# First steps of the second attention placed among the last products of the first expert layer

### What is the reference?

```python
x = jnp.ones((4, 256, 256))
# layer 0, experts: 64 experts of 32 columns, top 6 by sigmoid score, capacity 128 per
# expert, and a shared one of 64 columns; h = silu(x @ gate) * (x @ up) * weight; y = h @ w_down
x = _layernorm(x + y)
# layer 1, attention: 16 heads of 128
q = apply_rope(rmsnorm(x @ Wq + bq, qn_w), pos)        # Wq, Wlk, Wlv: (256, 2048)
k = apply_rope(rmsnorm(x @ Wlk + blk, kn_w), pos)
v = x @ Wlv + blv
w = softmax over groups of 4 tokens of (x @ Wcmp + bcmp)
entries = sum of w * x over each group                 # 64 compressed entries
ck, cv = entries @ Wk + bk, entries @ Wv + bv          # ck also normed and rotated
# each head attends to the top 8 entries and to a window of 128 tokens; @ Wo + bo; layernorm
```

### What was edited?

The second attention's first steps become a list of their own, which TensorE takes step by step between chunks of `down` of the second half; VectorE and GpSimd take theirs ahead of the norms of that half's tiles, ScalarE behind its last `silu`. The slots stay in the last part. Buffers of attention and cross attention get other places, and the biases are loaded in two portions: columns 0 to 1535 when 13 chunks of the second half are done, the rest, with `bo`, when all 17 are.

```diff
+def beside(steps, others):
+    for step in steps:
+        if step == "beside":
+            next(others, None)
+    rest(others)

 # ffn, tensor: down(b, t), in the loop over chunks c
+                if b and c and c % 4 == 0:
+                    if layer == 0 and t == 0 and c == 4:
+                        pe.wait_ge(h_ready, HB * FC)
+                    yield "beside"
 # ffn, vector
         for n in (2, 3, 4):
+            yield "beside"
             output(n)
 # ffn, gpsimd
         for n, (b, tile, tiles, _) in enumerate(pieces):
+            if b and tile == 0:
+                yield "beside"
 # ffn
-    def gates_used(sp):
-        sp.wait_ge(h_ready, HB * FC)
+    def gates_used(sp, chunks):
+        sp.wait_ge(h_ready, FC + chunks)

 # attn1, tensor (the same steps as before, now with a yield behind each)
+        def first_steps():
+            pe.wait_ge(g.d_loaded, g.d_loads * 16)
+            pe.wait_ge(*first_rows)
+            turn(before[0])
+            yield
+            pe.wait_ge(ring_out, 1)
+            entry_weights(0)
+            project(0, 0)
+            yield
+            pe.wait_ge(wl_in, 1)
+            project(0, 1)
+            yield
+            yield
+            pe.wait_ge(pj_out, 2)
+            entries(0)
+            yield
+            project(0, 2)
+            yield
+            turn(before[1])
+            yield
+            pe.wait_ge(cv_in, 1)
+            project(0, 3)
+            yield
+            turn(before[2])
+            yield
+            turn(before[3])
+            project(0, 4)
+            yield
+            turn(before[4])
+            yield
+            project(0, 5)
+            yield
+            turn(before[5])
 # attn1, vector: first steps, end
+            for u in (1, 2, 3):
+                norm_in(0, u)
+                unit_normed(0, u)
+                if u == 2:
+                    dve.wait_ge(g.d_bias_loaded[2], 16)
+                bias_in(0, u + 2)
+                if u == 2:
+                    yield
 # attn1, buffers (cut)
-    xT = w.f32(2, HC, S)
-    qT, kT, v = w.f32(2, HG, S), w.f32(2, HG, NC + S), w.f32(2, NT, HG * P)
+    w = Carve(g.rest)
+    kT, qT0, ent = w.f32(2, HG, NC + S), w.f32(HG, S), w.f32(HC, P)
+    w = Carve(g.work, 1536, 6144)
+    xT1, qT1, v1 = w.f32(HC, S), w.f32(HG, S), w.f32(NT, HG * P)
 # biases
-                sp.dma_start(dst, d["d_" + n].partition_broadcast(P)).then_inc(loaded, 16)
+                sp.dma_start(dst[:, 0:1536], d["d_" + n][0:1536].partition_broadcast(P)).then_inc(loaded, 16)
+        def load_attn1_rest(sp):
+            s = g.d_rest_loaded
+            for n, dst in zip("bq blk blv".split(), bias):
+                sp.dma_start(dst[:, 1536:2048], d["d_" + n][1536:2048].partition_broadcast(P)).then_inc(s, 16)
+            sp.dma_start(g.d_v[11], d["d_bo"].partition_broadcast(P)).then_inc(s, 16)

 # middle part
                     load_attn1(sp)
-                    gates_used(sp)
+                    gates_used(sp, 13)
                     load_attn1_rows(sp)
+                    gates_used(sp, FC)
+                    load_attn1_rest(sp)
 # tensor, and likewise vector
-                    ahead = c.tensor(pe)
+                    ahead, first = c.tensor(pe), d.tensor(pe)
                     b.tensor(pe, ahead)
-                    rest(ahead)
+                    beside(ahead, first)
 # scalar
                     rest(ahead)
+                    d.scalar(act)
 # gpsimd
-                    c.gpsimd(pool)
+                    for _ in c.gpsimd(pool):
+                        d.gpsimd(pool)
```

More of the change, by code:

```diff
@@ L773, in tensor @@
                 pe.wait_ge(down_loaded, 32)
-            down(b, 0)
+            yield from down(b, 0)
             if ahead:
                 turn_tokens(b + 1)
-            down(b, 1)
+            yield from down(b, 1)
             if ahead:
                 logits(b + 1)
-            down(b, 2)
+            yield from down(b, 2)
             if ahead and layer == 0:
                 positions(b + 1)
-            down(b, 3)
+            yield from down(b, 3)
     def scalar(act):
@@ L1003, in store @@
         sp.wait_ge(g.out_sent, 16 * len(pieces))
-    return Stage(tensor, scalar, vector, gpsimd), gates_used, store
+    return Stage(tensor, scalar, vector, gpsimd), gates_used, store, (room_free, 2)
 FP8_MAX = 448.0
@@ L1652, in fp8_step, with attn1 @@
     return nc.vector.tensor_scalar(m, m, FP8_LEAST, FP8_STEP, ALU.max, ALU.mult)
-def attn1(nc, g):
+def attn1(nc, g, first_rows):
     NH, HG, NC, RATIO = 16, 4, 64, 4
-    ps, w = g.ps, Carve(g.work)
+    ps = g.ps
     wq, wlk, wlv, wo, wck, wcv, wcmp = g.d_w
@@ L1672, in attn1 @@
     (ck_ready,) = g.sems("d_ck")
-    xT = w.f32(2, HC, S)
-    qs = w.f32(3, HG * P)
-    sq = w.f32(2, HG * P)
-    rot = w.f32(2, 2, HG * P // 2)
-    qT, kT, v = w.f32(2, HG, S), w.f32(2, HG, NC + S), w.f32(2, NT, HG * P)
+    w = Carve(g.work, 12288, 15072)
+    xT0, sq, rot = w.f32(HC, S), w.f32(2, HG * P), w.f32(2, 2, HG * P // 2)
+    crot, lmax = w.f32(2, P // 2), w.f32(NC)
+    w = Carve(g.work, 6144, 8192)
+    qs, r = w.f32(3, HG * P), w.f32(NT, H)
+    v0 = Carve(g.work, 512, 1536).f32(NT, HG * P)
+    w = Carve(g.rest)
+    kT, qT0, ent = w.f32(2, HG, NC + S), w.f32(HG, S), w.f32(HC, P)
+    w = Carve(g.work, 1536, 6144)
+    xT1, qT1, v1 = w.f32(HC, S), w.f32(HG, S), w.f32(NT, HG * P)
+    xT, qT, v = (xT0, xT1), (qT0, qT1), (v0, v1)
     pr = w.f32(2, 384)
@@ L1683, in attn1 @@
     spx, rep = sp2[:, :, 0, :], sp2[:, :, 1, :]
+    w = Carve(g.work, 8192, 12288)
     pTs = w.f32(2, 256)
     cx = w.f32(2, 2, S)
-    r = w.f32(NT, H)
     wl, xw = r[:, 0, :], r[:, 1, :]
-    lmax = w.f32(NC)
-    ent = w.f32(HC, P)
-    cks, csqr, crot = w.f32(P), w.f32(P), w.f32(2, P // 2)
     w = Carve(g.big, AT_D + 17152)
@@ L1693, in attn1 @@
     cvn = w.f32(P)
+    cks, csqr = w.f32(P), w.f32(P)
     nmx, rs = w.f32(2, 2), w.f32(2, 2)
@@ L1784, in rotate_unit, with tensor @@
                       (rope_q if kind == "q" else rope_k)[:, t, :], rot[:, i % 2], HG)
-    def tensor(pe, ahead):
+    def tensor(pe, ahead=None):
         def project(b, u):
@@ L1796, in project @@
             for c in range(HC):
-                last = nc.tensor.matmul(ps[:, PJ_BANK[u % 2], :], xT[:, b % 2, c, t * P:(t + 1) * P], wt[:, c, cols],
+                last = nc.tensor.matmul(ps[:, PJ_BANK[u % 2], :], xT[b % 2][:, c, t * P:(t + 1) * P], wt[:, c, cols],
                                         start=c == 0, stop=c == HC - 1)
@@ L1827, in entry_weights @@
             for c in range(HC):
-                last = nc.tensor.matmul(ps[:, PJ_BANK[1], 0:S], wcmp[:, c, :], xT[:, b % 2, c, :],
+                last = nc.tensor.matmul(ps[:, PJ_BANK[1], 0:S], wcmp[:, c, :], xT[b % 2][:, c, :],
                                         start=c == 0, stop=c == HC - 1)
@@ L1839, in entries @@
             last.then_inc(c_ps, 1)
[L1841 to L1859, removed]
+        def first_steps():
[31 more added lines that the diff above has]
+            turn(before[5])
+        if ahead is None:
+            return first_steps()
         def scores(b, n):
             h = head_of(n)
-            q, kk = qT[:, h // 4 % 2, h % 4, :], kT[:, h // 4 % 2, h % 4, :]
+            q, kk = qT[h // 4 % 2][:, h % 4, :], kT[:, h // 4 % 2, h % 4, :]
             if h % 4 == 0:
@@ L1889, in values @@
                 nc.tensor.matmul(out, cvp[:, i, :], pTs[:, m % 2, :], start=True, stop=False)
-                nc.tensor.matmul(out, v[:, h // 4 % 2, 0, cols], pT[:, h % 4, 0:S], start=False, stop=False)
-                last = nc.tensor.matmul(out[:, P:S], v[:, h // 4 % 2, 1, cols], pT[:, h % 4, S:384],
+                nc.tensor.matmul(out, v[h // 4 % 2][:, 0, cols], pT[:, h % 4, 0:S], start=False, stop=False)
+                last = nc.tensor.matmul(out[:, P:S], v[h // 4 % 2][:, 1, cols], pT[:, h % 4, S:384],
                                         start=False, stop=True)
@@ L1946, in tensor, with scalar @@
                 next(ahead)
-    def scalar(act, ahead):
+    def scalar(act, ahead=None):
         def squares(b, u):
@@ L1961, in turned @@
             if kind == "t":
-                ins = nc.scalar.activation(xT[:, b % 2].rearrange("p c s -> p (c s)"), bank, ACT.Copy)
+                ins = nc.scalar.activation(xT[b % 2].rearrange("p c s -> p (c s)"), bank, ACT.Copy)
             elif kind == "c":
@@ L1972, in turned @@
                 first = t * P + (0 if what == "q" else NC)
-                dst = (qT if what == "q" else kT)[:, k % 2, :, first:first + P]
+                dst = (qT[k % 2] if what == "q" else kT[:, k % 2])[:, :, first:first + P]
                 ins = nc.scalar.activation(dst, bank.rearrange("p (h s) -> p h s", h=HG), ACT.Copy,
@@ L2016, in heads, with first_steps @@
                                  ACT.Copy).then_inc(p_ready, 1)
[L2018 to L2028, removed]
+        def first_steps():
+            turned(before[0])
+            entry_exps(0)
```

(110 more changed lines are left out.)

### What did one profiled run look like?

One profiled execution on the slowest core, in us unless ns is written; L12 is line 12 of the kernel. 1 busy time (PEld: TensorE's weight loads), 2 busy tenths in 40 slices (PEclk: granted clock), 3 DMA queues, 4 the chain that ended last, 5 costly groups with the idle time before them and its releaser, 6 DMA issues. The chain is left out here.

```text
span 1692.0 us, 23637 instructions
## 1 busy us (share of the span) xinstructions
PE 1540.1 (91%) x7335; PEld 1121.8 (66%) x7370; DVE 1055.1 (62%) x2782; ACT 772.2 (46%) x1900; POOL 769.4 (45%) x903
## 2 busy tenths in 40 slices
PE   7999769999999999999995898989989998999998
PEld 6889557787777787647463465666656667854646
DVE  4798457777777776633414777876876776653331
ACT  3566357777777777411101444444444444321010
POOL 4986245656656665301013566655755752210101
PEclk9999979999999999999997999999999999999999
DMA  8444383322331330530021000000000015000000
GB/s 307 154 186 179 138 346 128 132 91 100 125 122 54 141 133 2 218 106 1 0 89 62 1 1 1 1 1 1 1 1 1 1 63 188 1 1 1 13 1 13
DMA packets 37773, 131.35 MB, mean 78 GB/s; under 512 B 6192, under 2 KB 22833, under 8 KB 24849
## 3 DMA queue, kind: packets, MB, share of 16 engines
q1 hardware_dynamic: 37648, 129.84, 20.4%
HBM read 107.81 MB, written 22.02 MB: 77 GB/s over the span
## 5 line engine op out<-in xcount | busy, mean ns | idle before, releaser
L126 POOL TENSOR_TENSOR x_and_work<-x_and_work 128x512 f32<-128x512 f32 (+1 forms) x22 | 23.7, 1076 | 404.7 <-DVE x_and_work L118 404.2
L1797 PE MATMUL ps<-big,x_and_work 128*128 128x512 f32 x384 | 190.2, 620 | 10.7 <-DVE big L2137 7.2
L808 ACT ACTIVATE x_and_work<-ps 128x512 f32<-128x512 f32 (+1 forms) x68 | 40.6, 597 | 235.7 <-PE ps L703 235.7
L1609 POOL TENSOR_TENSOR x_and_work<-x_and_work 128x512 f32<-128x512 bf16 x64 | 73.9, 1155 | 145.9 <-DVE x_and_work L1652 145.9
L924 DVE TENSOR_TENSOR x_and_work<-ps,x_and_work 128x512 f32<-128x512 f32 (+1 forms) x66 | 45.6, 691 | 137.7 <-PE ps L709 136.9
L1822 PE MATMUL ps<-consts,x_and_work 128*128 128x128 f32 x532 | 86.3, 286 | 47.7 <-POOL x_and_work L1779 18.9
L703 PE MATMUL ps<-x_and_work,side 128*128 128x512 f32 (+1 forms) x272 | 129.7, 599 | 0.0
L1220 PE MATMUL ps<-ring,xq 128*128 128x512 f32 x384 | 117.5, 437 | 12.6 <-issue 6.1
L709 PE MATMUL ps<-x_and_work,side 128*128 128x512 f32 (+1 forms) x272 | 127.8, 592 | 0.0
L738 PE MATMUL ps<-big,x_and_work 128*128 128x256 f32 (+1 forms) x544 | 123.8, 384 | 0.0
L1822 PEld LDWEIGHTS ps<-consts,x_and_work 128*128 128x128 f32 x532 | 62.8, 145 | 90.8 <-POOL x_and_work L1779 35.8
(11 more groups left out here) (325 smaller groups left out, 4085.2 us busy)
## 6 DMA issues: line engine op xcount, KB each, us to landing
ring<-blocks SPq DMA_DIRECT2D x48, 1024.0 KB, 5.0
blocks<-ring SPq DMA_DIRECT2D x20, 1024.0 KB, 3.9
wproj<-blocks SPq DMA_DIRECT2D x8, 1024.0 KB, 12.6
side<-in_f_wg SPq DMA_DIRECT2D x2, 2112.0 KB, 11.5
side<-in_f_wu SPq DMA_DIRECT2D x2, 2112.0 KB, 15.1
big<-in_b_wproj SPq DMA_DIRECT2D x1, 4096.0 KB, 29.0
big<-in_f_wd SPq DMA_DIRECT2D x2, 2048.0 KB, 16.6
big<-in_b_wq SPq DMA_DIRECT2D x1, 2048.0 KB, 12.6
```

The lines of the kernel that those rows point to most:

```text
L1609: nc.gpsimd.tensor_tensor(sp[:, pair % 2, :], ybf[:, pair % 2, :], mbf[:, pair % 2, :], ALU.add)
L1797: last = nc.tensor.matmul(ps[:, PJ_BANK[u % 2], :], xT[:, b % 2, c, t * P:(t + 1) * P], wt[:, c, cols], start=c == 0, stop=c == HC - 1)
```

### How long did it take before?

| what | value |
|---|---|
| median of 3 runs | 1704.25 us (1697.73 to 1704.32) |
| profiled execution, its own time | 1694.17 us |
| profiled execution, span | 1692.0 us |
| busy: PE, PEld | 1540.1 us (91%), 1121.8 us (66%) |
| busy: DVE, ACT, POOL | 1055.1 (62%), 772.2 (46%), 769.4 (45%) |
| mean granted TensorE clock | 0.973 |

### What did the forecast say?

A chain from engine to engine, not any one engine, was taken to bound the 35 us of first steps. -35 + 17 + 2 = -16, taken as -18 for the clock: 1686 us, 8 in 10 between 1675 and 1696.

### Faster or slower?

The kernel now needs 0.94% less time.

| | before | changed |
|---|---|---|
| median | 1697.73 us (5 runs, 1695.14 to 1704.32) | 1682.64 us (5 runs, 1681.40 to 1693.87) |
| ratio | | 0.9906, 95% interval 0.9881 to 0.9932 |
| profiled execution, time and span | 1694.17, 1692.0 us | 1693.87, 1691.8 us |

The kernel is about 15 us faster. The profiled execution of the changed kernel happens to be its longest, and its span equals that of before, so the two traces have to be laid against each other stage by stage and not by their ends.

What follows compares the result with a forecast made beforehand.

Steps and rivals of the forecast that it cites:

- The 35 us that go: First steps before the first scores: a chain from engine to engine, laid under the products, saves 35 us.
- TensorE's own work, put at 17 us: Second-half products: six units at 1.88 us, six turns at 0.66, about 1.8 for entry weights and entries, added at full clock.
- subtract 1 to 2 us: First steps' own work: the 17 us may be 1 to 2 too high, as they paid a clock of 0.79.
- Stalls of TensorE, 1 to 3 us: Among the products: some turns arrive before their unit is rotated, with output(2) between them in VectorE's order; charged 1 to 3 us.
- The route by which the change could have lost: At 13 inserted steps, 2 us stalls each: 26 us plus 17 of work, giving about 1712 us; slower given 0.03.
- The boundary between the parts stays: Behind the last product: the empty 4.5 us remain, since the last two tiles are still normalised there.
- "Nothing more is gained or lost" in the slots: Slots behind the first scores: they start as cold as before (clock 0.89 over 930 to 960), so no change there.

Runs made afterwards that it cites:

- the second trace: The changed kernel run once more, unaltered, on the chip of the follow-up runs: 1683.35 us median of 6 runs, ratio 0.9923 to the kernel before.

### Why was the prediction right, and where steps of it missed?

**What set the time.** The change made the kernel about 15 us faster (1697.73 to 1682.64, ratio 0.9906; 0.9923 when repeated) because a chain of 35 us that ran alone now lies under 31 us of back-to-back products, to which it adds only the 14.4 us of its own products. From the first product of the second half to the first scores of the second attention it took 70.6 us before and 50.7 after. With the same steps placed behind the products, everything else as changed, it took 66.8 us and the kernel 1701.18 us, no faster than before (ratio 1.0008) and 17.8 us slower than the woven kernel that ran beside it (1683.35). About 5 us of the gain were lost again in the slots, the loop that follows: the new layout puts the position tables, which GpSimd's rotation multiplies with, at a multiple of four columns instead of one column past it, and the products with them take longer. With the tables moved on by one column the changed kernel took 1678.30 instead of 1683.35 us.

**The 35 us that go: right.** The prediction took off the whole stretch between the boundary and the first scores (895.03 to 930.18), and it is gone. The reason given, that a chain from engine to engine and no single engine bound it, was confirmed: placed behind the products, with no idle boundary ahead of it, it still took 33.6 us, of which TensorE waited 13 us for GpSimd, VectorE and ScalarE; before it had waited 11.6.

**TensorE's own work, put at 17 us: mis-sized, it is 14.4.** The stretch of products grew from 30.9 to 45.3 us. The prediction took the durations that the profile draws for groups of instructions (the bars) as their cost, 1.88 us for a unit of 128 rows by 512 columns and 0.66 for a turn (the transposing of four tiles). Bars overlap; from start to start it is 1.72 and 0.44. Six units, five turns of four tiles and one of one (0.11), 0.86 for the entry weights and 0.89 for the entries make 14.4, which is the growth to a tenth. The prediction did subtract 1 to 2 us, but for the clock, not for this; that this went the right way is luck.

**Stalls of TensorE, 1 to 3 us: there were none.** It is busy for 45.30 of 45.30 us, and the growth of the stretch is used up by the products. The route by which the change could have lost, a stall of 2 us at each of 13 steps, did not open at any of them: between two steps lie four chunks of 0.43 us, and VectorE and GpSimd, nearly idle there before, did each step's share in time.

**The boundary between the parts stays: right.** It went from 4.5 to 5.4 us. The exact sum for the stretch is then -35.15 + 14.4 + 0.9 = -19.9.

**"Nothing more is gained or lost" in the slots (the loop behind the first scores): this is the step that failed.** The prediction looked only at whether the slots start cold, which they do (clock 0.86 over the first 30 us, 0.89 before). It did not look at what the new layout does to instructions that stay the same. The slots went from 476.0 to 481.5 us, and 480.2 in the second trace. GpSimd's rotation products went from 637 to 728 and from 412 to 455 ns, and TensorE's waits for the rotation from 11.4 to 14.4 us. Moving the tables by one column brought them back to 639 and 413 ns, the waits to 11.6 us and the slots to 473.0 us; taking the tables of the old kernel to a multiple of four columns gave it 729 and 457 ns and made it slower by 0.34% (0.16 to 0.52).

**The total.** 1686 us was forecast, 18 less than a median of 1704.25; 1682.64 was measured, 15 less than 1697.73, to which further runs had brought the median of before. The two misses, 4 us too much for work and stalls and 4 to 5 us of slots not seen, work against each other in the difference, and that -18 came within 3 us of -15 is partly luck. The time in microseconds came out lower than forecast because the starting figure was high.

**What the clock had to do with it.** The granted clock was 1.00 in the stretch without gaps, and 0.82 for the chain placed right behind it, where TensorE was busy for 20.71 of 35.40 us. The Trainium skill, "TensorE: Matmul & The Clock Gate", Part 1, says that the throttled clock is the default and that activity releases it; the traces agree. The idle boundary is not what made the chain long: from its first turn to the end of its last it took 34.2 us behind the boundary and 33.6 when it began right behind products at full clock. How its length divides between the waits and the slower products among them, no run separates.

### What carries over to other kernels?

Here a chain that hops between engines cost its whole length, 35 us, while it stood alone, and only TensorE's start-to-start work, 14.4 us, once it was cut into steps and laid under a stretch in which TensorE was saturated and the others nearly idle. Look for such a pair, and count that work from start to start and not from bars. When a change moves buffers, compare the mean duration of the instructions it did not touch, form by form: an untouched line that grew by 14% is the quickest sign that the layout has a price of its own. When a stage outside the change differs by several microseconds between two traces, look at its granted clock and take a second trace before explaining it.

### What was not expected of the hardware?

The start of a float32 table changed the speed of a GpSimd product of two operands. A product of 128x256 with the table took 637 and 639 ns where the tables start one column (4 bytes) past a multiple of four columns, and 728 and 729 ns where they start at a multiple; of 128x128, 412 and 413 against 454 to 457 ns. It was so in both layouts and in both directions. It does not rest on the drawn durations alone: a whole rotation, from the start of its first product to the end of its addition, took 2.25 us with the one start and 2.42 or 2.43 with the other, and the kernel 5 us less or more. The Trainium skill, "SBUF — State Buffer", section "Operand start alignment", says that a float32 operand must start at a multiple of 4 bytes; both starts keep to that, and the runs agree in so far as both work and show that they differ in speed. Why the start at the rounder place is the slower one, whether it matters by itself or relative to the other operand, and which of the other starts are fast is not shown; only these two were tried.
